# Anchor tiles packed and summed on chip, their scatter-additions put at the end of the list loop

## The edit

Rows of the anchor lists are packed one behind another over the borders of lists, 1,184 rows in 10 row tiles. A row tile that holds rows of several anchors is worked on once for each of them (25 anchor tiles in all, as before), with a mask of the rows that belong to the anchor. VectorE adds each result into an array on chip (`ring`); ten scatter-additions of it to one chain follow behind the loop. The anchor tiles no longer all come first: nine do, the other 16 stand among the routed tiles, two in every twelve. The routed tiles need all row scatters, so that wait now stands before tile 9 and not 25. A row in `rows_d` shrinks from 305 to 258 numbers. The loop's body has twelve tiles, not four; the table's arithmetic is rewritten and has a fourth row; the sums are read in the order 1, 2, 3, 0 and in more pieces; a second fill of the anchor lists' rows and ten filler products on TensorE are added.

```diff
-ROW = D + LISTS + 1
+ALPHA_COL, TOKEN_COL = D + EXPERTS, D + EXPERTS + 1
+ROW = TOKEN_COL + 1
...
 ROUTED_TILES = (TOKENS * TOPK + EXPERTS * (P - 1)) // P
...
-ANCHOR_TILES = (TOKENS + ANCHORS * (P - 1)) // P
+ANCHOR_PACKED = -(-TOKENS // P)
+ANCHOR_TILES = ANCHOR_PACKED + ANCHORS - 1
 XT = ROUTED_TILES + ANCHOR_TILES
...
-FILL_ROW = NT * TP
-SUM_ROWS = 11 * P
+RING = D + 1
+SUM_ROWS = NT * TP
+SPARE_ROW = SUM_ROWS + 16
+SUMS = SPARE_ROW + 2 * 96
...
+LEAD, BODY, TURNS = 16, 12, 7
+FIRST_ROUTED = 9
...
+def is_anchor(i):
+    return 0 <= i < FIRST_ROUTED or (LEAD <= i < XT and (i - LEAD) % BODY in (2, 8))
...
+def adds_before(i):
+    return sum(not is_anchor(k) for k in range(i % CH, i, CH))
...
-PIECES = [[(0, NT)], [(0, NT)], [(0, 6), (6, NT)], [(0, 4), (4, 7), (7, 9), (9, 10), (10, NT)]]
...
+PIECES = [[(0, 3), (3, 6), (6, 9), (9, NT)]] * 3 + [[(0, 4), (4, 7), (7, 9), (9, 10), (10, NT)]]
+LAST_CHAINS = [1, 2, 3, 0]
...
+        ring = sb("ring", [P, ANCHOR_PACKED * RING])
...
-        fresh = sb("fresh", [P, P])
...
+        table = sb("table", [1, 4, P], I32)
+        valid = turn
...
+            for i in range(LEAD):
+                body(i, i, None)
+            with eng.Fori(1, TURNS + 1) as j:
+                for q in range(BODY):
+                    body(BODY * j + (LEAD - BODY + q), LEAD + q, j)
+            for i in range(LEAD + BODY * TURNS, XT):
+                body(i, i, None)
...
             sp.dma_start(rows_d[0:DUMMY_ROW, :].rearrange("(l r) n -> r l n", r=LIST_ROWS)[0:P, :, :],
                          padrow[:, :].unsqueeze(1).to_broadcast([P, LISTS, ROW])).then_inc(empty, 16)
+            lo = EXPERTS * LIST_ROWS - P
+            sp.dma_start(rows_d[lo:lo + ANCHORS * LIST_ROWS, :].rearrange("(l r) n -> r l n", r=LIST_ROWS)[0:P, :, :],
+                         padrow[:, :].unsqueeze(1).to_broadcast([P, ANCHORS, ROW])).then_inc(empty, 16)
...
+            def load_rows(i, u, j):
+                if isinstance(i, int) and i == FIRST_ROUTED:
                     sp.wait_ge(scat, 16 * NT * TOPK)
...
-            for c in range(CH):
-                sp.wait_ge(added[c], 16 * (XT // CH))
-                by_partition = sums_d[c][0:FILL_ROW, :].rearrange("(p t) n -> p t n", t=NT)
-                for q, (lo, hi) in enumerate(PIECES[c]):
-                    sp.dma_start(sums[:, c, lo:hi, :], by_partition[:, lo:hi, :]).then_inc(fin_ld[c][q], 16)
+            for k, c in enumerate(LAST_CHAINS):
+                sp.wait_ge(added[c], 16 * (adds_before(XT + c) + (ANCHOR_PACKED if k == CH - 1 else 0)))
+                by_partition = sums_d[c][1:SUM_ROWS + 1, :].rearrange("(p t) n -> p t n", t=NT)
+                for q, (lo, hi) in enumerate(PIECES[k]):
+                    sp.dma_start(sums[:, k, lo:hi, :], by_partition[:, lo:hi, :]).then_inc(fin_ld[k][q], 16)
...
+            pool.wait_ge(empty, 32)
...
-            def add_rows(i, u, anchor):
+            def add_rows(i, u, j):
+                if is_anchor(u):
+                    return
                 c = u % CH
-                pool.wait_ge(Y_ok, i + 1)
+                pool.wait_ge(Y_ok, in_turn(routed_before, u, j) + 1)
                 pool.nop(nofuse=True)
                 pool.indirect_dma_start(sums_d[c], bass.IndirectOffsetOnAxis(ap=tok[:, c:c + 1], axis=0),
                                         Y[:, c, :], None, compute_op=ALU.add).then_inc(added[c], 16)
             groups(pool, add_rows)
+            c = LAST_CHAINS[-1]
+            pool.wait_ge(acc_ok, ANCHOR_TILES)
+            pool.wait_ge(tok_ok, 1)
+            pool.wait_ge(added[c], 16 * adds_before(XT + c))
+            for t in range(ANCHOR_PACKED):
+                pool.indirect_dma_start(sums_d[c], bass.IndirectOffsetOnAxis(ap=tok_anchor[:, t:t + 1], axis=0),
+                                        ring[:, t * RING:t * RING + D], None, compute_op=ALU.add).then_inc(added[c], 16)
...
             def table_rows():
                 pe.wait_ge(cols_ok, 1)
-                for q in range(3):
-                    pe.matmul(B[6][0:1, q * P:(q + 1) * P], tcol[:, q:q + 1], ident[:, :], start=True, stop=True)
-                pe.matmul(B[6][:, 3 * P:4 * P], ones[:, :], dups[:, :], start=True, stop=True).then_inc(table_ps, 1)
+                for q, column in enumerate((0, 8, 1, 9)):
+                    pe.matmul(B[6][0:1, q * P:(q + 1) * P], tcol[:, column:column + 1], ident[:, :], start=True, stop=True)
+                pe.matmul(B[1][:, 0:2 * P], ones[:, :], edges[:, :, :].rearrange("p a b -> p (a b)"),
+                          start=True, stop=True).then_inc(table_ps, 1)
...
+            stay_busy(10, 5, w_sgu)
...
+            def list_tile(i, u, j):
+                behind = j is not None or i >= 1
+                if behind:
+                    weights = down_weights(i - 1, u - 1)
+                up(i, u)
+                if j is not None or i + 2 < XT:
                     turn_rows(i + 2, u + 2)
-                if not isinstance(i, int) or i >= 1:
-                    down(i - 1, u - 1, is_anchor(i - 1, anchor))
+                if behind:
...
+                if u > 0 and not is_anchor(u - 1):
+                    weigh(i - 1, u - 1, j)
+            def weigh(i, u, j):
+                c = u % CH
                 act.wait_ge(D_ps, i + 1)
                 act.wait_ge(meta_ok, i + 1)
-                if not isinstance(i, int) or i >= CH:
-                    act.wait_ge(added[u % 4], (i - u % 4) * (16 // CH))
-                act.copy(tok[:, u % 4:u % 4 + 1], tok_of[:, bass.ds(i, 1)])
-                act.activation(Y[:, u % 4, :], B[6 + u % 2][:, 0:D], ACT.Copy, scale=wcol[:, bass.ds(i, 1)]).then_inc(Y_ok, 1)
+                if adds_before(u) > 0:
+                    act.wait_ge(added[c], 16 * in_turn(adds_before, u, j))
+                act.copy(tok[:, c:c + 1], tok_of[:, bass.ds(i, 1)])
...
+            step(dve.tensor_scalar(cnt_i[:, 0, :], counts, float(P - 1), None, ALU.add))
+            step(dve.tensor_scalar(cnt_i[:, 0, :], cnt_i[:, 0, :], 7, 7, ALU.logical_shift_right, ALU.logical_shift_left))
+            dve.tensor_copy(mine[:, 0:E], cnt_i[:, 0, 0:E])
+            step(dve.tensor_copy(mine[:, E:LISTS], counts[:, E:LISTS]))
+            dve.tensor_tensor_scan(row_end[:, 0:E], ones[:, 0:E], mine[:, 0:E], 0.0, ALU.mult, ALU.add)
+            step(dve.tensor_tensor_scan(row_end[:, E:LISTS], ones[:, E:LISTS], mine[:, E:LISTS], 0.0, ALU.mult, ALU.add))
...
+            dve.tensor_tensor(picked[:, 0:3, :], of_lists, mine.unsqueeze(1).to_broadcast([P, 3, LISTS]), ALU.mult)
+            step(dve.tensor_tensor(picked[:, 3:7, :], tabf[:, 0:4, :], mine.unsqueeze(1).to_broadcast([P, 4, LISTS]), ALU.mult))
+            step(dve.reduce_sum(tcol[:, 0:7], picked, axis=AX.X))
...
+            dve.tensor_scalar(edges[:, 0, :], ident[:, :], from_c, None, ALU.mult)
+            dve.tensor_scalar(edges[:, 1, :], ident[:, :], to_c, None, ALU.mult)
+            dve.tensor_tensor(row_c, base_c, t_c, ALU.subtract)
             dve.tensor_scalar(weight_c, weight_c, float(D), None, ALU.add).then_inc(cols_ok, 1)
...
+            dve.tensor_copy(table[:, :, :].rearrange("p a b -> p (a b)"), B[6][0:1, 0:4 * P]).then_inc(table_ok, 1)
+            step(dve.tensor_scalar(edges[:, :, :].rearrange("p a b -> p (a b)"), B[1][:, 0:2 * P], pcol, None, ALU.is_gt))
+            step(dve.tensor_tensor(valid[:, :], edges[:, 1, :], edges[:, 0, :], ALU.subtract))
+            dve.memset(H_anchor[:, :, :], 0.0)
...
+            def place_of(i):
+                return entry(mybir.EngineType.DVE, 3, i, (ANCHOR_PACKED - 1) * RING)
+            def columns(i, v):
+                at = entry(mybir.EngineType.DVE, 2, i, ALPHA_COL)
+                return at, ring[:, bass.ds(place_of(i) + D, 1)] if is_anchor(v) else None
+            def take_rows(i, v, cols):
+                at, token = cols
+                mask = valid[:, bass.ds(i, 1)]
                 dve.wait_ge(T_ps, i + 1)
-                if dyn or i >= 2:
+                if not isinstance(i, int) or i >= 2:
                     dve.wait_ge(U_ps, i - 1)
                 dve.tensor_copy(GT[:, v % 2, :, :].rearrange("p k s -> p (k s)"), B[v % 2][:, 0:D]).then_inc(gt_ok, 1)
-                at = entry(mybir.EngineType.DVE, 2, i, ROW - 1)
-                dve.tensor_tensor(wcol[:, bass.ds(i, 1)], G[:, v % 4, bass.ds(at, 1)], fresh[:, bass.ds(i, 1)], ALU.mult)
-                dve.tensor_copy(tok_of[:, bass.ds(i, 1)], G_i[:, v % 4, ROW - 1:ROW]).then_inc(meta_ok, 1)
-            def hidden(i, u, anchor):
+                dve.tensor_tensor(wcol[:, bass.ds(i, 1)], G[:, v % 4, bass.ds(at, 1)], mask, ALU.mult)
+                if is_anchor(v):
+                    if not isinstance(i, int) or i >= 1:
+                        dve.wait_ge(meta_ok, i)
+                    dve.scalar_tensor_tensor(token, G[:, v % 4, TOKEN_COL:ROW], mask, token, ALU.mult, ALU.add).then_inc(meta_ok, 1)
+                else:
```

(168 more changed lines are left out.)

67 lines of the change are left out of this document (26 added, 41 removed).

## The program it belongs to

```python
_, topidx = jax.lax.top_k(masked, 6)              # 6 of 32 experts for each token
tw = jnp.take_along_axis(scores, topidx, axis=-1)
tw = tw / (tw.sum(-1, keepdims=True) + 1e-20) * 0.2
eo = silu(x @ w_gate[e]) * (x @ w_up[e]) @ w_down[e]          # hidden width 128
routed = sum over the 6 experts of tw * eo
lg = topidx[:, 0] // 2                            # 1 of 16 anchors for each token
anchor = silu(x @ a_gate[lg]) * (x @ a_up[lg]) @ a_down[lg]   # hidden width 64
shared = silu(x @ s_gate) * (x @ s_up) @ s_down
out = h + routed + shared + 0.1 * anchor
```

## Where the time went without the edit

| what | value |
|---|---|
| median of 3 runs | 454.46 us (453.28 to 456.69) |
| profiled execution, its own time | 451.98 us |
| its span | 450.3 us |
| TensorE busy | 360.8 us (80%) |
| GpSimd busy | 285.5 us (63%) |
| VectorE busy | 261.4 us (58%) |
| ScalarE busy | 204.1 us (45%) |
| additions to `sums_d` on GpSimd (L417) | 112, 173.4 us, 1549 ns each |
| row scatters on GpSimd (L397) | 77, 107.9 us, 1401 ns each |
| gathers of rows | 112 of 152.5 KB |

### One profiled run, no edit

How to read it: one execution, slowest core, us unless ns; L and a number is a source line. 1 busy time by engine, 2 the same in 40 slices (tenths; PEclk the granted TensorE clock), 3 DMA queues, 4 the chain that set the end, 5 groups by cost and what they waited for, 6 DMA issues and landing times.

```text
span 450.3 us, 10175 instructions
## 1 busy us (share of the span) xinstructions
PE 360.8 (80%) x2494; PEld 301.6 (67%) x2495; DVE 261.4 (58%) x1082; ACT 204.1 (45%) x584; POOL 285.5 (63%) x200
## 2 busy tenths in 40 slices
PE   5999999899999868545887889989899999988000
PEld 3787778686886747434666678878788788777000
DVE  0566889868778768684554445445445454444055
ACT  1151252425225133201656667677667677666100
POOL 3000006858668786877788888888888888888500
PEclk9999999799599889856998999999999999999655
DMA  8999999843319733994799999999999999997888
GB/s 231 310 312 316 365 392 357 177 101 74 88 36 378 188 94 76 300 319 123 156 163 156 157 157 156 157 153 159 144 164 155 154 156 152 156 158 112 170 214 234
DMA packets 66078, 85.80 MB, mean 191 GB/s; under 512 B 16680, under 2 KB 60486, under 8 KB 65574
## 3 DMA queue, kind: packets, MB, share of 16 engines
q1 hardware_dynamic: 35510, 59.82, 43.9%
q0 software_dynamic: 29680, 24.95, 37.8%
q10 hardware_dynamic: 864, 0.73, 0.6%
HBM read 45.86 MB, written 39.47 MB: 189 GB/s over the span
## 4 chain that ended last, share of the span: by engine, by line
PE 29%; DVE 22%; DMA 18%; issue 14%; ACT 7%; POOL 4%; ACTq 3%; SPq 1%; DVEq 1%; POOLq 0%
DMA sums_d<-e_sb,tok 13%; PE B L735 5%; PE B L747 4%; PE B L435 4%; POOL sums_d L417 4%; PE B L470 3%; DMA e_sb<-rows_d 3%; ACTq L276 2%; DMA W<-sums_d 2%; PE B L723 2%; PE B L539 2%; ACT e_sb L922 2%; ACT UPW L899 2%; DVE e_sb L1141 1%; DVE stats L951 1%
## 5 line engine op out<-in xcount | busy, mean ns | idle before, releaser
L417 POOL DMA_INDIRECT sums_d<-e_sb,tok x112 | 173.4, 1549 | 35.3 <-issue 26.4
L397 POOL DMA_INDIRECT rows_d<-xrow,slot x77 | 107.9, 1401 | 102.7 <-issue 89.8
L735 PEld LDWEIGHTS B<-e_sb,UPW 128*128 128x128 f32 x796 | 106.8, 194 | 10.0 <-issue 4.0
L735 PE MATMUL B<-e_sb,UPW 128*128 128x128 f32 x796 | 109.9, 279 | 0.0
L747 PE MATMUL B<-W,e_sb 128*128 x224 | 74.4, 414 | 18.2 <-DVE e_sb L1335 8.9
L1335 DVE TENSOR_TENSOR e_sb<-e_sb,B 128x128 f32<-128x128 f32 (+1 forms) x112 | 32.3, 289 | 79.8 <-ACT e_sb L910 55.1
L899 ACT COPY UPW<-W 128x512 f32 (+1 forms) x112 | 63.0, 563 | 5.0 <-DVE fresh L1307 5.0
L747 PEld LDWEIGHTS B<-W,e_sb 128*128 128x128 f32 x224 | 34.2, 193 | 31.2 <-issue 30.4
L922 ACT ACTIVATE e_sb<-B,wcol 128x256 f32<-128x256 f32 x112 | 53.1, 474 | 0.0
L723 PE MATMUL B<-ident,e_sb 128*128 128x128 f32 x224 | 44.6, 282 | 8.0 <-DMA e_sb<-rows_d 6.8
L1319 DVE COPY e_sb<-B 128x256 f32<-128x256 f32 x112 | 47.1, 421 | 5.9 <-PE B L723 4.0
(11 more groups left out here) (171 smaller groups left out, 439.5 us busy)
## 6 DMA issues: line engine op xcount, KB each, us to landing
e_sb<-rows_d SPq DMA_DIRECT2D x112, 152.5 KB
rows_d<-padrow SPq DMA_DIRECT2D x1, 7320.0 KB, 33.6
W<-in_wx SPq DMA_DIRECT2D x1, 6643.0 KB, 48.7
sums_d<-padrow SPq DMA_DIRECT2D x4, 1408.0 KB
W<-in_wx SPq DMA_DIRECT2D x10, 516.5 KB
W<-in_wx SPq DMA_DIRECT2D x1, 4576.0 KB
W<-in_pt SPq DMA_DIRECT2D x4, 666.0 KB, 6.9
W<-sums_d SPq DMA_DIRECT2D x2, 1232.0 KB, 10.1
```

The source lines that it names most:

```text
L397: pool.indirect_dma_start(rows_d, bass.IndirectOffsetOnAxis(ap=slot[0:n, t, j:j + 1], axis=0), xrow[0:n, t, :], None).then_inc(done, 16)
L417: pool.indirect_dma_start(sums_d[c], bass.IndirectOffsetOnAxis(ap=tok[:, c:c + 1], axis=0), Y[:, c, :], None, compute_op=ALU.add).then_inc ...
L735: mm = pe.matmul(B[2 + u % 2][:, m * P:(m + 1) * P], UPW[:, u % 2, at:at + P], GT[:, u % 2, k, :], start=k == 0, stop=k == KC - 1)
```

## On the chip

New time over old: 0.9698, so faster.

The changed kernel takes 444.5 us (median of four, 439.25 to 446.83) beside 454.16 us before: ratio 0.9698, 95% interval 0.9609 to 0.9788, about 3% faster.

A forecast was written before the change was run, and what follows sets the result against it. GpSimd's issue of scatter-additions was taken to bound the list loop, with the transfer engines close behind. The terms, -15 us for the earlier last addition, +1 contention and -6 tail, gave -20 us, near 434 us, range 426 to 446.

The forecast's parts named there:

- GpSimd's issue of scatter-additions sets the pace: List loop: GpSimd, 18.6 us for twelve tiles with ten additions, stays the bound, closely ahead of the transfers at 17.7 us.
- the 28 us: List loop: 97 additions instead of 112, 15 x 1.86 = 28 us less GpSimd work.
- part is given back at the start: Loop start: the first routed tile needs all row scatters, so the last addition comes only 15 us before 422.48.
- The reading that the transfers would not bind: Loop's transfer engines: additions and gathers ask 17.7 us for twelve tiles with ten additions, under GpSimd's 18.6 us.
- The gather was put at 0.51 us: Transfer engines in the loop: a row of 258 numbers instead of 305 takes the gather from 0.61 to about 0.51 us.
- The first addition near 228 us: Loop start: last row scatter at 213.90 us, about 5 us landing, 4.6 us gather, some 3 us through the engines.
- some 3 us through the engines: Loop start: the first routed tile's way from its landed gather to its first addition, some 3 us.
- The table arithmetic, which the prediction took for hidden: Before the loop: the longer table arithmetic hides behind the row scatters; no time was added for it.
- 96 steps of 1.86 us: List loop: from the first addition near 228 us, 96 steps put the last of the 97 near 407 us.
- contention: List loop: 1 us added because the transfers' 17.7 us come close to GpSimd's 18.6 us.
- 6 us off the tail: After the last issue: three chains read and summed while the ten additions run, 6 us off 28 us.
- The rival: List loop: transfers or VectorE keep every tile at 1.86 us, ten additions on top, near 465 us; slower by over 1%: 0.05.

## Review

### Why the prediction was right, and where it was wrong

**The main cause of the gain: the ten appended additions cost 7 us and not 19.6, since three of four sums are read back under them.** In the traces (the repeated run of the changed kernel, span 437.5 us, beside 450.3 before) the last addition for a routed tile comes 20.2 us earlier, 402.32 for 422.48 us, and the ten additions use that up: the last issue of all is at 421.95 us. What follows it shrinks from 27.8 to 15.55 us, and that is nearly the whole difference of the spans. When the reads of the four sums were made to wait for the ten additions, with nothing else altered, the kernel took 455.61 us instead of 439.3, and the kernel before took 453.61 beside it: without the overlap nothing is gained. When the ten additions were left out, the span fell by 6.9 us. The earlier end of the loop is needed as much as the overlap; no run takes it away alone.

**What held.** The prediction said that GpSimd's issue of scatter-additions sets the pace, that 15 of 112 fewer save 28 us of it, that part is given back at the start, and that the tail gets shorter because sums are read meanwhile. 434 us (426 to 446) was forecast and 444.5 us measured, near the edge of the range; 439.3 us in the repetition. The direction was right, and each of these parts shows in the traces, the 28 us as 19 in the stretch of the additions. That the number came so near is in part luck: two misses of the loop, 15 us together, were half paid by one of the tail. The reading that the transfers would not bind held too: they were busy for 88% of the loop, and for 95% in a faster variant. Its term did not hold. The gather was put at 0.51 us from a row of 258 numbers; the row has 290 and the gather takes 0.65 us. What fell was the additions' share, 1.15 to 0.91 us. The text ahead of the prediction has the same slip.

**What failed, term by term**, against the span of 430.3 us that its sum gives (450.3 - 20) and the measured 437.5:

- *The first addition near 228 us*: the last row scatter, about 5 us to land, a gather of 4.6 and "some 3 us through the engines". It came at 234.31 us, +6.3. GpSimd stood still for 18.3 us after its last scatter, waiting for ScalarE. The mis-sized term is the 3 us. TensorE transposes the first routed tile at 227.04 us, and 7.3 us pass from there to its addition, since the code transposes a tile two tiles before it multiplies it:

```profile
227.04 0.38 PE L767 MATMUL B<-ident,e_sb 128*128 128x128 f32 x2
229.53 1.16 PE L779 MATMUL B<-e_sb,UPW 128*128 128x128 f32 x8
233.04 0.48 ACT L972 ACTIVATE e_sb<-B,wcol 128x256 f32<-128x256 f32 x1
```

  The trace of before already had more than 3 us: its first gather landed at 210.29 us, and ScalarE began to weigh that tile at 214.57. So this term makes 4.3 of the 6.3 us. Another 0.7 are a later last scatter (213.90, now 214.63). The rest, about 1.5 us, is that the scatters were not what the first routed gather waited for. It was issued at 223.75 us, 7.8 us after the end of the last scatter's issue where the prediction had 5, and was in use 3.3 us later and not 4.6. SyncE shows no wait for the scatters there; the gather needs the buffer of the tile four before it, the sixth anchor tile, and VectorE had read that only at 223.21 us:

```profile
223.00 0.21 DVE L1406 SCALAR_TENSOR_TENSOR ring<-e_sb,turn,ring 128x1 f32 x1
223.75 0.33 SPq L393 DMA_DIRECT2D e_sb<-rows_d  x1
```

  The last of the nine anchor tiles in front go at 1.67 us each, in a chain of TensorE and VectorE in which every tile's addition into the on-chip sums takes VectorE 0.48 us:

```profile
224.82 0.71 PE L779 MATMUL B<-e_sb,UPW 128*128 128x128 f32 x4
226.49 0.71 PE L779 MATMUL B<-e_sb,UPW 128*128 128x128 f32 x4
228.16 0.71 PE L779 MATMUL B<-e_sb,UPW 128*128 128x128 f32 x4
```

  The anchor tiles also began late. The table arithmetic, which the prediction took for hidden, put the first gather off from 204.86 to 207.32 us. No run shortens the table or the anchor tiles alone, so this part is read from the trace and not tested.

- *96 steps of 1.86 us* from the first of the 97 additions to the last, 178.6 us. They took 187.64, +9.0, of which +1 was allowed for as contention. The additions for routed tiles came every 1.954 us. Buffers for weighed tiles are handed out by the tile's number, and an anchor tile uses none. For the three tiles after it, the buffer was last used three additions ago, not four: three steps are 5.57 us, and an addition issued at 305.30 us could be followed from the same buffer only at 311.35, 6.05 us later. GpSimd idles up to 1 us, some 12 times. With buffers handed out by the count of routed tiles the step fell to 1.888 us, the gaps from 12 to 3 and the time from 439.3 to 433.03 us; the intervals of the two ratios overlap, but the five runs compared took 430.19 to 433.92 us, and no run of the changed kernel itself took less than 437.5. With the anchor tiles spread evenly over the chains the gaps stayed, and the two runs compared took 438.76 and 442.27 us, no less than without. The Trainium skill, DMA: Bandwidth & Descriptors, Rules for kernel authors, says that an accumulating transfer reads its destination and writes it later, so that another one over the same bytes has to wait for the first one's semaphore. The code waits so in each chain, and no run here leaves the wait out; what the trace shows is its price, 4.7 us from the start of the issue to landing. The prediction also left out that TensorE, whose pace it read as 1.54 us a tile, has hardly more room than GpSimd: six tiles are 9.2 us at that pace, five additions 9.3. From 300 to 380 us TensorE was busy for 77.88 us, and for 79.45 with the buffers by the count.

- *6 us off the tail*. It was 12.3, 6.3 more. The wait for landing (13.13 to 3.81 us) and the last read (8.17 to 4.12 us) both shrank, since hardly anything else is left to read by then: with the ten additions left out, and the sums read beside the last addition again, the two took 7.93 and 10.84 us. This term carried the result and was the smaller gain in the sum.

6.3 + 9.0 - 1.0 - 6.3 is 8.0 us. The sum had rounded 15.9 us down to 15, which takes 0.9 off and leaves about the 7.2 us between 430.3 and 437.5.

The rival, that every tile keeps 1.86 us and the ten additions come on top (465 us), did not come about: six tiles with five additions took 9.81 us (301.54 to 311.35 us), 1.64 each. Leaving the ten additions out made the kernel 6.9 us shorter by its span, not 19.6.

### What to carry to other kernels

When an engine's queue sets the pace, removing work from it pays only from when its first item is ready to when its last is issued: look at what feeds the first item, and at how many items lie between two uses of a buffer once some tiles skip it. Hand buffers out by the count of items that use them, not by the loop's index. Look also at the engine that comes next: here TensorE was within 3% of full when GpSimd's work had been cut. Work that has to be appended at the end costs least if it touches one of several partial results, so that the others are read back under it: here 19.6 us of appended issue cost 7.

### What the runs showed of the hardware

- A scatter-addition of 128 rows of 256 numbers takes GpSimd 1.55 us to issue and mostly a gap of 0.30 us before the next; four of the ten at the end of the first profile, and three in the repetition, took 1.6 to 2.3 us, while the sums were being read and added. With the reads made to wait for them all ten took 1.55 or 1.56 us, so the longer ones go with the reads or VectorE's adding; which of the two was not tried.
- The same additions took 1.15 us of the transfer engines each when they ran every 1.85 us, and 0.91 us when they ran every 1.95 us with a slightly smaller gather beside them; with the buffers by the count, every 1.89 us, it was 1.02. Why was not tried.
- Ten filler products before the loop made no difference to the time that could be measured: without them the kernel took 441.57 us with a ratio of 0.9725, against 0.9714 with them. TensorE's granted clock from 210 to 220 us was 0.53 without and 0.83 with them, a mean of its two levels, 1.2 and 2.4 GHz (0.5 and 1.0). Without them TensorE stood still before that and in it for 2.81 and 1.87 us, waiting for gathers. The Trainium skill, TensorE: Matmul & The Clock Gate, Part 1, has it that the array's clock is held back by default and that activity releases it; the two windows agree.
